# Wide attention stages on eight cores: the attention step ahead of the scores of two heads, and ScalarE's exponent last in even iterations

## What was changed

On TensorE the function that scores one head becomes one that scores two. All four waits stand in front of both heads, with the counts of the second; its place moves behind the turn and the attention step. On ScalarE the exponent of an even iteration moves behind the copy of the turned probabilities and the read of the attended head; in odd iterations it stays where it was.

```diff
-            def wide_score(i, h):
-                n, u = HEADS * i + h, (HEADS * i + h) // 2
-                pe.wait_ge(front_read[0], front_use(0, f"wide{i} q{h}") + 1)
-                pe.wait_ge(key_read, n + 1)
+            def wide_scores(i, first):
+                u = (HEADS * i + first) // 2
+                pe.wait_ge(key_read, HEADS * i + first + 2)
                 pe.wait_ge(learned_key, u + 1)
-                wait_count(pe, w_shifted, n - 1)
-                for t in range(TILES):
-                    for j in range(2):
-                        ...
-                mm.then_inc(w_scored, 1)
+                wait_count(pe, w_shifted, HEADS * i + first)
+                pe.wait_ge(front_read[0], front_use(0, f"wide{i} q{first + 1}") + 1)
+                for h in (first, first + 1):
+                    for t in range(TILES):
+                        for j in range(2):
+                            ...
+                    mm.then_inc(w_scored, 1)
@@ TensorE, wide(i)
                     fill(f"wide{i}", it, pieces=slice(0, 1))
-                    if it < HEADS and it % 2 == 0:
-                        for h in (it, it + 1):
-                            wide_score(i, h)
                     if 1 <= it < HEADS + 1:
                         late_projections(i, it, "turn")
                         wide_turn(i, it - 1)
@@
                     if it == HEADS and i == 1:
                         wide_attend(i, HEADS - 1)
+                    if it < HEADS and it % 2 == 0:
+                        wide_scores(i, it)
                     fill(f"wide{i}", it, pieces=slice(1, None))
@@ ScalarE, wide(i)
                     fill(f"wide{i}", it, pieces=slice(0, 1))
-                    if it < HEADS:
+                    if it % 2 and it < HEADS:
                         wide_exponent(i, it)
                     if 1 <= it < HEADS + 1:
                         wide_read_turned(i, it - 1)
                     if it >= 2:
                         wide_head_high(i, it - 2)
+                    if it % 2 == 0 and it < HEADS:
+                        wide_exponent(i, it)
                     fill(f"wide{i}", it, pieces=slice(1, None))
```

More of the change, by code:

```diff
@@ L838, in wide_query @@
                 mm.then_inc(front_full[0], 1)
-            def wide_score(i, h):
-                n, u = HEADS * i + h, (HEADS * i + h) // 2
-                pe.wait_ge(front_read[0], front_use(0, f"wide{i} q{h}") + 1)
-                pe.wait_ge(key_read, n + 1)
+            def wide_scores(i, first):
+                u = (HEADS * i + first) // 2
+                pe.wait_ge(key_read, HEADS * i + first + 2)
                 pe.wait_ge(learned_key, u + 1)
-                wait_count(pe, w_shifted, n - 1)
-                for t in range(TILES):
-                    for j in range(2):
[L850 to L853, removed]
-                mm.then_inc(w_scored, 1)
+                wait_count(pe, w_shifted, HEADS * i + first)
[3 more added lines that the diff above has]
+                        for j in range(2):
+                            at = (t // 2 * 2 + j) * KEYS
+                            mm = pe.matmul(score_banks[h % 2][HALVES[t % 2], at:at + KEYS],
+                                           q_wide[:, h % 2, t * P + j * SEQ:t * P + (j + 1) * SEQ],
+                                           key_store(u)[:, h % 2, 2 * t + j, :], start=True, stop=True)
+                    mm.then_inc(w_scored, 1)
             def wide_turn(i, h):
```

## The computation

```python
def _cross_attention(q_in, kv_in, wq, bq, wk, bk, wv, bv, wo, bo, bias_k, bias_v):
    qh = (q_in @ wq + bq).reshape(b, q_len, H, K)        # H = 16, K = 128
    kh = (kv_in @ wk + bk).reshape(b, t, H, K)
    vh = (kv_in @ wv + bv).reshape(b, t, H, K)
    kh = concatenate([kh, bias_k], axis=1)
    vh = concatenate([vh, bias_v], axis=1)
    logits = einsum('bqhk,bthk->bhqt', qh, kh) / sqrt(K)
    weights = softmax(logits, axis=-1)
    ctx = einsum('bhqt,bthk->bqhk', weights, vh).reshape(b, q_len, H * K)
    return ctx @ wo + bo
...
x = x + _cross_attention(layer_norm(x, ...), xf_1, ...)  # stage wide0
x = x + _cross_attention(layer_norm(x, ...), xf_2, ...)  # stage wide1
```

## Where the time went without the edit

| | |
|---|---|
| median of 3 runs | 410.41 us (410.34 to 414.93) |
| the profiled execution | 412.26 us, span of its slowest core 410.5 us |
| spans of the eight cores | 404.5 to 410.5 us |
| busy, share of the span | TensorE 94%, its weight loads 83%, VectorE 59%, ScalarE 59%, GpSimd 31% |
| chain that ended last | TensorE 63%, issue 20%, ScalarE 6%, VectorE 4%, GpSimd 4%, DMA 3% |
| from 184 to 378 us (wide stages) | TensorE 189.87 of 194.00 us, its loads 168.82, ScalarE 114.55, VectorE 106.44, GpSimd 57.98; granted clock 1.00 |

### One profiled run, no edit

The page is one execution under the profiler, slowest core; times in us unless marked ns, Lnnn a source line. Parts: engine busy times, 40 slices in busy tenths (PEclk is TensorE's granted clock), DMA queues, the critical chain, the costliest instruction groups (busy, mean ns, idle before and its releaser), DMA issues.

```text
span 410.5 us, 8394 instructions; the slowest of 8 cores (404.5 to 410.5 us)
## 1 busy us (share of the span) xinstructions
PE 386.1 (94%) x3234; PEld 339.7 (83%) x3234; DVE 242.6 (59%) x495; ACT 242.2 (59%) x456; POOL 127.1 (31%) x150
## 2 busy tenths in 40 slices
PE   6787999899899999999999999999989999999897
PEld 6786788787799876676899899899868889889897
DVE  6646776856684485645455634554646556576742
ACT  3747665557586575446565645646457565676762
POOL 2454644463113052112542634044404111111300
PEclk9869999999999999999999999999999999999999
DMA  7954233220032504100205332051001310311001
GB/s 187 263 160 149 80 108 137 66 77 2 2 122 83 209 0 155 51 2 1 79 2 180 136 121 75 7 178 53 2 0 53 105 51 2 103 54 53 2 2 51
DMA packets 9991, 32.42 MB, mean 79 GB/s; under 512 B 1312, under 2 KB 3168, under 8 KB 9952
## 3 DMA queue, kind: packets, MB, share of 16 engines
q1 hardware_dynamic: 9952, 31.88, 24.2%
HBM read 30.31 MB, written 0.52 MB: 75 GB/s over the span
## 4 chain that ended last, share of the span: by engine, by line
PE 63%; issue 20%; ACT 6%; DVE 4%; POOL 4%; DMA 3%; SPq 1%; POOLq 0%; ACTq 0%; DVEq 0%
PE bank L483 32%; PE bank L891 6%; PE bank L731 5%; PE bank L873 4%; DMA chain_raw<-in_chain 3%; POOL probs_wide L1783 2%; PE bank L786 2%; PE bank L634 2%; PE bank L851 2%; PE bank L805 2%; PE bank L467 1%; PE bank L863 1%; PE bank L603 1%; ACT q_block L1050 1%; PE bank L614 1%
## 5 line engine op out<-in xcount | busy, mean ns | idle before, releaser
L1783 POOL TENSOR_TENSOR probs_wide<-exp_wide,inv_sum 128x256 f32<-128x256 f32 x32 | 19.6, 613 | 120.6 <-DVE inv_sum L1599 120.6
L1310 DVE TENSOR_TENSOR chain_lo<-chain_raw,chain_hi 128x1024 fp32r<-128x1024 f32 x28 | 39.2, 1413 | 17.7 <-ACT chain_hi L990 17.7
L1208 ACT ACTIVATE q_wide<-bank,columns 128x512 f32<-128x512 f32 x32 | 22.0, 687 | 38.2 <-PE bank L483 38.0
L1736 POOL TENSOR_TENSOR kv_lo<-kv_raw,kv_hi 128x512 fp32r<-128x512 f32 x22 | 31.1, 1437 | 30.5 <-ACT kv_hi L996 30.5
L483 PE MATMUL bank<-xT_hi,chain_hi 128*128 128x256 f32 (+1 forms) x148 | 38.8, 344 | 1.6 <-ACT q_wide L1208 0.9
L990 ACT ACTIVATE chain_hi<-chain_raw 128x1024 fp32r<-128x1024 f32 x28 | 29.1, 1053 | 15.1 <-DMA chain_raw<-in_chain 8.9
L483 PE MATMUL bank<-xT_lo,chain_hi 128*128 128x256 f32 (+1 forms) x148 | 36.7, 329 | 0.1
L483 PE MATMUL bank<-xT_hi,chain_lo 128*128 128x256 f32 (+1 forms) x148 | 36.3, 327 | 0.0
L1714 POOL TENSOR_TENSOR rstd<-rstd,minus_half 128x2 f32<-128x2 f32 x14 | 10.2, 729 | 71.6 <-DVE rstd L1346 71.6
L891 PE MATMUL bank<-chain_hi,head_hi 128*128 128x256 f32 x104 | 30.3, 291 | 0.0
L483 PE MATMUL bank<-kv_hi,cT_hi 128*128 128x256 f32 x128 | 27.7, 298 | 2.0 <-ACT early_store L1007 2.0
(11 more groups left out here) (194 smaller groups left out, 1070.2 us busy)
## 6 DMA issues: line engine op xcount, KB each, us to landing
chain_raw<-in_chain SPq DMA_DIRECT2D x28, 512.0 KB, 4.3
kv_raw<-in_kv SPq DMA_DIRECT2D x11, 768.0 KB, 4.6
contexts<-in_kv SPq DMA_DIRECT2D x5, 768.0 KB, 4.2
v_there<-v_here SPq DMA_DIRECT2D x8, 128.0 KB, 3.5
rows<-in_rows SPq DMA_DIRECT2D x1, 640.0 KB, 10.1
contexts<-in_ctx SPq DMA_DIRECT2D x2, 256.0 KB, 3.5
x_norm<-in_xT SPq DMA_DIRECT2D x1, 512.0 KB, 7.8
early_store<-in_ctxT SPq DMA_DIRECT2D x1, 512.0 KB, 12.7
```

The source lines that it names most:

```text
L1208: nc.scalar.activation(q_wide[:, h % 2, :], front[0][:, :], ACT.Identity, bias=col(f"bq_w{i}", h)).then_inc(front_read[0], 1)
L1310: nc.vector.tensor_tensor(chain_lo[:, at, :], chain_raw[:, b % CHAIN_RAW, :], chain_hi[:, at, :].bitcast(F32), ALU.subtract).then_inc(chai ...
L1736: nc.gpsimd.tensor_tensor(kv_lo[:, at, part], raw_of(u)[:, part], kv_hi[:, at, part].bitcast(F32), ALU.subtract).then_inc(kv_low, 1)
L1783: nc.gpsimd.tensor_tensor(probs_wide[:, h % 2, :, :], exp_wide[:, h % 2, :, 0:SEQ], inv, ALU.mult).then_inc(w_normed, 1)
```

## On the chip

New time over old: 1.0103, so slower.

The changed kernel takes 414.81 us (median of 20 runs, 413.69 to 416.69) against 410.40 us for the kernel before, run beside it: a ratio of 1.0103, 95% interval 1.0085 to 1.0121. It is slower, by 3.5 to 5.0 us. Runs in which a whole die had a lower granted clock, here two of the kernel before (457.07 and 456.03 us), are left out of every ratio in this text.

The account below looks back on a forecast made before the run. TensorE was taken to bound the two wide stages. From 410.4 us, 5.1 us came off for load gaps closed and 1.5 us was added for turns waiting on POOL: 406.8 us, range 403.0 to 411.5.

Parts of the forecast that it names:

- the gain: Load gaps ahead of the scores in the wide stages: closing them saves 5.1 us of at most 7.6.
- the price: Turns of even iterations: scores come about 1.3 us later, so three iterations wait 0.5 us each, 1.5 us back.
- TensorE bounds the stages, so only its own gaps count.: Two wide stages: other engines wait for TensorE far longer than it for them; what counts is its gaps closed or opened.
- The gap put down to "issue" ahead of the scores, 5.0 us, gives back half.: Ahead of the scores, 14 load gaps under "issue", 5.0 us: half the waits are gone, so 2.5 us is saved.
- The 2.6 us in which the scores wait for ACT's read of the second query go whole.: Ahead of the scores, 10 gaps: turn and attention step, 1.3 us of work, cover ACT's 1.14 us; all 2.6 us saved.
- the example: Second head's scores wait for ACT's query read, 328.06 to 328.75; the turn and attention step would then stand in between.
- The later scores use up the slack of the turn; three iterations lose 0.5 us each.: At the turn, 1.49 us slack after POOL's probabilities falls to roughly nothing; three late second-stage iterations cost 1.5 us together.
- The case named for the other side: Most of 16 even iterations' turns wait for POOL by 0.6 us or more, 9.6 us; 5.1 paid back, giving 414.9 us.
- ACT's later exponent costs nothing.: On ACT in even iterations: the later exponent costs nothing by itself, standing behind reads that will be ready sooner.

## Review

### Why the prediction was wrong

Forecast were 406.8 us (403.0 to 411.5) and a small gain; measured 414.81 us, a ratio of 1.0103 to the 410.40 us of before. The main cause of the slowdown: at the even iterations that have little TensorE work behind the scores, and in iteration 0, the change makes the first head's scores later, and TensorE then waits for the probabilities. Its wait for them at the turns grew from 3.0 us (4 turns) to 8.1 us (6 turns); the two wide stages got 3.1 us longer on every core with a steady clock. Of the two terms of the forecast, the gain was put at 5.1 us and brought about 1.4; the price was put at 1.5 us and was about 4.5.

- *TensorE bounds the stages, so only its own gaps count.* Right in the main: the stretches that grew by more than 0.1 us are those in which TensorE waited longer, for the probabilities or for the second query. Not every gap in its load row was one of TensorE's, though.
- *The gap put down to "issue" ahead of the scores, 5.0 us, gives back half.* This step failed. Where it stood alone, it gave back nothing. In four pairs of iterations of the first stage the gap of 0.35 us vanished and the pair went from 14.69 to 14.74 us. The gap was in the row of the loads only: before the change the last 512-column matmuls ahead of the scores ran from 199.62 to 200.23 us, and the scores' loads began at 200.16, so the array had work in it nearly all the while. In the second stage the same gap stood beside another of 0.25 us, and closing both gave 0.3 us a pair; how much of that was which, no run separates. The Trainium skill, "TensorE: Matmul & The Clock Gate", section "Wait — 56ns, not 53.3ns?", puts back-to-back 512-column matmuls at the full clock 215.7 ns apart. In this trace three groups of two such matmuls start 0.45 us apart, 0.23 us each, a little more than the page has. A load gap must be held against the matmul row before it is counted as lost.
- *The 2.6 us in which the scores wait for ACT's read of the second query go whole.* Half right. Ten such gaps of 0.25 to 0.35 us were gone. Where a turn and an attention step stand in between, and nothing else opened, a pair of iterations became 0.3 us shorter: 1.0 us over the three pairs from turn 5 to 11 of the second stage. But the example was iteration 6 of the second stage, and iteration 0 has neither. There the single wait for both queries holds back the first head's scores behind the read of the second query, and the first turn comes at 5.0 us instead of 4.16, in both stages. The load gap ahead of the scores became 1.27 us there, from 0.36 and 0.25. With the waits split by head again, and nothing else changed, iteration 0 was back at 4.16 us and the two stages 1.4 us shorter.
- *The later scores use up the slack of the turn; three iterations lose 0.5 us each.* The mechanism was right, the size and the places were not; this is the term that failed most. The 3.0 us that TensorE already waited for POOL were taken for waits of late iterations of the second stage. Only 0.45 us of them were; 2.1 us stood at the first turns of the two stages and 0.4 at the next odd one of the second, so the trace of before already pointed at the start of each stage. From the end of the first head's scores to their turn is a chain of 3.2 us through DVE, ACT and POOL. TensorE's work behind them must cover it. A full iteration of the second stage still has 3.2 us and did not wait, as forecast: POOL was 0.10 us ahead of the turn, where a slack of 1.49 had been expected to shrink to 0.2 or nothing. But iteration 2 of each stage, which has no output projection yet, was not seen: its turn waits 1.4 us (0 and 0.4 before). Iterations 12 and 14 of the second stage, with half a projection, wait 0.7 and 1.85 us, and their pairs grew by 0.5 and 0.9 us. With the old order in those four iterations the second stage was 1.9 us shorter, the first 0.3 us. The case named for the other side, 414.9 us, comes close to the measured time by luck: it had most of 16 turns waiting, 9.6 us more in all, and 5.1 us paid back; the waits grew by 5.1 us over six turns, and about 1.4 us were paid back.
- *ACT's later exponent costs nothing.* Right: it began 0.04 us after its input was ready. With ACT's exponent alone back in its old place, ahead of the copy and the read, the two stages were 3.0 us longer.
- *The clock* was not in the sum. After the wait of 1.85 us the granted clock fell from 1.00 to 0.50 on five of eight cores, the slowest among them, and cost each 1.0 to 1.4 us in the second stage. In a second profile of the same kernel it fell on one. With iteration 14 of the second stage alone in the old order it fell on none, and the kernel took 413.88 us against 415.20, by the ratios to the kernel before 1.0 us less, which is no more than the shorter wait took off the stage. The Trainium skill, "TensorE: Matmul & The Clock Gate", section "Part 1: The HAM clock gate (the "warmup" mystery)", says that the clock is set by how busy the array has been of late, between 1.2 and 2.4 GHz only, and that its changes vary from run to run. The granted clocks of 0.50 and 1.00 in the first two profiles, and the five cores against one, agree; in the profiles of later runs some cores, those of one die above all, also show stretches at 0.81, for which the two levels don't account.

The sum as it should have stood, for a core with a steady clock: iteration 0 +1.7 us, turns 1 to 5 of both stages +0.8 (with a gain of about 0.4 in it, from iteration 4 of the second), iterations 12 and 14 of the second stage +1.4, iterations 6 to 10 of it -1.0, the rest of the first stage +0.3 (and 0.05 back at the end): +3.1 us. The measured 4.4 us of the medians leave 1.3 us. The fall of the clock costs a core that has it about as much (71.25 us for the second stage on the slowest core against 70.0), but that it makes up the rest is not shown: the time is that of the slowest core, and in the same execution a core without the fall took 412.6 us against 413.0. Measured again beside the kernel before, with the fall on one core only, the changed kernel stood at a ratio of 1.0081, which is 3.3 us, close to the 3.1.

The old order in iteration 2 of both stages and in 12 and 14 of the second, together with waits by head everywhere, took 416.67 us where the kernel before took 417.02, and the two stages 0.65 us less than before the change: the two causes account for the loss. What the fall of the clock takes of the median, and why it comes on some cores only, stays open. So does which core is the slowest: before the change the stages were equal on all eight within 0.1 us, but the first of them began between 178.4 and 184.5 us.

### What to carry to other kernels

When work is moved ahead of the producer of a chain, take the chain's length from the trace and hold it against what the engine has left to do behind the producer in every kind of iteration: the first, the ones before the pipeline is full, the late ones with half the work. A reordering that is neutral in the steady state is decided at these edges. And merge waits only where something stands between them and their last producer; in the first iteration nothing does.

### What the runs showed of the hardware that was not expected

A gap in the row of TensorE's weight loads need not be lost time: 0.35 us ahead of 64-column loads, closed by a reordering, returned nothing in the four pairs of the first stage, as the 512-column matmuls before them were still running. So the loads alone are not the best place to see a gap of TensorE. A wait of TensorE of 1.85 us was followed on 6 of 32 cores by a stretch of about 3.4 us at a granted clock of 0.50, in full work, costing 1.0 to 1.5 us in that stage; on 32 cores with a wait of 0.45 us there was none, and in the two profiles of the changed kernel the waits of 1.4 us at the turns of iterations 1 and 3 were followed by none. That the longer wait is the reason is not shown.
